# Attention scores from two float32r parts in 32 rows, on four row tiles of TensorE

**Trace summary.** How to read it: one execution, slowest core, us unless ns; L and a number is a source line. 1 busy time by engine, 2 the same in 40 slices (tenths; PEclk the granted TensorE clock), 3 DMA queues, 4 the chain that set the end, 5 groups by cost and what they waited for, 6 DMA issues and landing times.

```text
span 232.9 us, 7857 instructions
## 1 busy us (share of the span) xinstructions
PE 210.0 (90%) x2692; PEld 164.7 (71%) x2694; DVE 195.3 (84%) x583; ACT 159.5 (68%) x408; POOL 140.3 (60%) x350
## 2 busy tenths in 40 slices
PE   2885889988999999999999999998988996999973
PEld 1434567767888888888888888886776764788852
DVE  7896587888999899998999989988687467979992
ACT  2325057766778877778777787776776896688871
POOL 6756568756887888878788777885565435100000
PEclk9998599999999999999999999999999999799999
DMA  5966766787566666667656666665300000012214
GB/s 143 327 159 189 223 175 187 193 215 211 157 181 183 179 171 186 177 186 183 181 177 183 174 181 178 179 170 158 117 6 2 5 4 0 0 46 68 70 45 135
DMA packets 41927, 33.21 MB, mean 143 GB/s; under 512 B 28384, under 2 KB 36448, under 8 KB 41888
## 3 DMA queue, kind: packets, MB, share of 16 engines
q1 hardware_dynamic: 41456, 31.86, 49.1%
q10 hardware_dynamic: 432, 0.86, 1.1%
HBM read 23.92 MB, written 8.39 MB: 139 GB/s over the span
## 4 chain that ended last, share of the span: by engine, by line
PE 67%; SPq 10%; DVE 9%; DMA 7%; issue 3%; ACT 1%; POOL 0%; DVEq 0%; ACTq 0%; POOLq 0%
PE pO L810 13%; PE pS L780 11%; PE pT L793 10%; SPq L293 5%; PE pR L824 4%; PE pB L839 3%; PE pA L879 3%; DMA ka<-part_dram 2%; DMA qa<-nT 2%; SPq L289 2%; PE pA L887 2%; PE pA L880 2%; PE pB L832 2%; DVE nmax L578 2%; PE pO L923 2%
## 5 line engine op out<-in xcount | busy, mean ns | idle before, releaser
L578 DVE TENSOR_REDUCE nmax<-pS 128x4 f32<-128x512 f32 x128 | 86.4, 678 | 5.5 <-PE pS L780 4.8
L414 ACT ACTIVATE probs<-pT 128x512 f32<-128x512 f32 x128 | 76.9, 606 | 8.9 <-PE pT L793 4.6
L780 PE MATMUL pS<-ka,qa 96*128 96x128 bf16 x512 | 50.1, 222 | 3.1 <-DMA ka<-part_dram 2.7
L793 PE MATMUL pT<-qa,ka 128*128 128x128 bf16 x512 | 49.4, 219 | 2.6 <-DMA qa<-nT 2.4
L780 PEld LDWEIGHTS pS<-ka,qa 96*128 96x128 bf16 x512 | 33.2, 98 | 10.3 <-issue 5.9
L810 PE MATMUL pO<-probs,va 128*18 128x128 f32 x1024 | 40.5, 276 | 0.0
L793 PEld LDWEIGHTS pT<-qa,ka 128*128 128x128 bf16 x512 | 36.2, 98 | 4.8 <-DMA qa<-nT 3.1
L338 POOL TENSOR_TENSOR rstd<-ve,mhalf 128x1 f32<-128x1 f32 (+1 forms) x43 | 28.5, 663 | 13.8 <-DVE ve L607 13.6
L333 POOL TENSOR_SCALAR negmean<-mv 128x1 f32<-128x1 f32 (+1 forms) x43 | 10.0, 233 | 34.0 <-DVE mv L598 24.5
L810 PEld LDWEIGHTS pO<-probs,va 128*18 128x18 f32 x1024 | 22.5, 97 | 8.5 <-issue 4.8
L377 POOL TENSOR_TENSOR parts<-rest,zeros 128x256 bf16<-128x256 f32 x29 | 21.0, 724 | 1.0 <-DVE rest L696 1.0
(11 more groups left out here) (115 smaller groups left out, 460.2 us busy)
## 6 DMA issues: line engine op xcount, KB each, us to landing
qa<-part_dram SPq DMA_DIRECT2D x32, 288.0 KB
ka<-part_dram SPq DMA_DIRECT2D x96, 96.0 KB
part_dram<-parts SPq DMA_DIRECT2D x32, 192.0 KB, 2.8
ctx_sb<-ctxT SPq DMA_DIRECT2D x16, 128.0 KB, 3.9
out<-res SPq DMA_DIRECT2D x7, 256.0 KB, 2.3
xs<-x SPq DMA_DIRECT2D x2, 384.0 KB, 6.6
w_ffn<-W_ffn ACTq DMA_DIRECT2D x1, 514.5 KB, 7.0
qa<-nT SPq DMA_DIRECT2D x32, 12.0 KB
```

Source lines behind the costliest of these rows:

```text
L414: act.activation(probs[:, n % 2, u], pT[u % 2][:, :], ACT.Exp, scale=float(DK) ** -0.5).then_inc(exped, 1)
L578: dve.tensor_reduce(nmax[:, m % 2, u * QUAD:(u + 1) * QUAD], pS[u % 2][:, :].rearrange("p (h s) -> p h s", h=QUAD), AX.X, ALU.max, negate= ...
L780: mm = pe.matmul(pS[u % 2][:, j * P:(j + 1) * P], qa[0:MROW, n % RING, h], ka[0:MROW, n % RING, h], start=True, stop=True)
L793: mm = pe.matmul(pT[u % 2][:, j * P:(j + 1) * P], ka[:, n % RING, h], qa[:, n % RING, h], start=True, stop=True)
```

**Starting point.**

| | before |
|---|---|
| median of 3 runs | 233.59 us (232.43 to 234.03) |
| profiled execution, its own time | 234.77 us |
| span of the profiled execution | 232.9 us |
| busy share of PE, DVE, ACT, POOL | 90%, 84%, 68%, 60% |
| DMA queue of SP, share of 16 engines | 49.1%, 31.86 MB |
| chain that ended last | PE 67%, SP's queue 10%, DVE 9%, DMA 7% |

**Reference program.**

```python
def block(x, ctx):                       # 32 x 128 x 128 each
    x = x + tanh(g_xattn) * attn(layernorm(x), ctx, ctx)
    return x + tanh(g_ffn) * ffn(layernorm(x))

def attn(q, k, v):                       # per head h of 16, 8 columns each
    s = (q @ W_q[h].T) @ (k @ W_k[h].T).T / sqrt(8)
    return concat_h(softmax(s) @ (v @ W_v[h].T)) @ W_o.T + b_o

def ffn(x):                              # 128 -> 512 -> 128, weights rounded to -1, 0, 1
    return gelu(x @ ternary(W1).T + b1) @ ternary(W2).T + b2
```

**Modification.** q and k are split into two float32r parts. Their four products take 32 rows, and four units of four heads stand on the four row groups of TensorE. The parts are stored twice each by four transfers, and loaded by one transfer for q and one for k. The score products of two units of one entry and the transposed ones of two units of another are issued in turn. The maxima, in two float32r parts, are added to the transposed scores by a product with a tile of ones. One reduction and one exponential read two PSUM banks. The first layer norm runs on GpSimd.

```diff
-NPART = 3
-PROD = NPART * NPART * DK
-MROW = 96
+NPART = 2
+ROWS = NPART * NPART * DK
+SIDES = 2
+BEHIND = 2
+STORES = 4
+SIDE = H // SIDES
...
-        parts = sb("parts", [P, PRING, 2, NPART, P], BF16)
-        qa = sb("qa", [P, RING, H, P], BF16)
-        ka = sb("ka", [P, RING, H, P], BF16)
+        parts = sb("parts", [P, PRING, 2, NPART, P], F32R)
+        qk = sb("qk", [P, RING, 2, QUAD, P], F32R)
+        nm = sb("nm", [P, 2, QUAD * P], F32R)
+        add_rows = sb("add_rows", [P, P], F32R)
...
-        pS = [ps(f"pS{i}", [P, QUAD * P]) for i in range(2)]
-        pT = [ps(f"pT{i}", [P, QUAD * P]) for i in range(2)]
+        pSS = ps("pSS", [P, 2 * QUAD * P])
+        pTT = ps("pTT", [P, 2 * QUAD * P])
+        pS = [pSS[:, i * QUAD * P:(i + 1) * QUAD * P] for i in range(2)]
+        pT = [pTT[:, i * QUAD * P:(i + 1) * QUAD * P] for i in range(2)]
...
         @block.sync
-                    sp.dma_start(qa[MROW:MROW + NPART, m % RING], nT[:, m % 2]).then_inc(max_loaded[m % 2], 16)
+                    for i in range(NPART):
+                        sp.dma_start(nm[i:P:ROWS, m % 2].bitcast(F32),
+                                     nT[i * H:(i + 1) * H, m % 2].bitcast(F32)
+                                     ).then_inc(max_loaded[m % 2], 16)
...
-                    sp.dma_start(part_dram[m % RING].rearrange("w i r s -> r (w i) s"),
-                                 parts[:, m % PRING].rearrange("p w i s -> p (w i) s")
-                                 ).then_inc(parts_stored[m % RING], 16)
+                    for i in range(NPART):
+                        for w, rows in enumerate(("(j i k) u a s -> i (k u a) j s", "(i j k) u a s -> i (k u a) j s")):
+                            sp.dma_start(part_dram[m % RING, w].rearrange(rows, i=NPART, j=NPART)[i],
+                                         parts[:, m % PRING, w, i].bitcast(F32).unsqueeze(1).to_broadcast([P, NPART, P])
+                                         ).then_inc(parts_stored[m % RING], 16)
...
-                    qsrc = part_dram[m % RING, 0].rearrange("i (k h) s -> (i k) (h s)", k=DK)
-                    ksrc = part_dram[m % RING, 1].rearrange("j (k h) s -> k j (h s)", k=DK)
-                    sp.dma_start(qa[0:PROD, m % RING], qsrc.unsqueeze(1).to_broadcast([NPART * DK, NPART, H * P])
-                                 ).then_inc(aug_loaded[m % RING], 16)
-                    for i in range(NPART):
-                        rows = slice(i * NPART * DK, (i + 1) * NPART * DK)
-                        sp.dma_start(ka[rows, m % RING], ksrc).then_inc(aug_loaded[m % RING], 16)
+                    landed(sp, parts_stored, m, STORES)
+                    for w in range(2):
+                        sp.dma_start(qk[:, m % RING, w].bitcast(F32),
+                                     part_dram[m % RING, w].rearrange("r u a s -> u r (a s)")
+                                     ).then_inc(aug_loaded[m % RING], 16)
...
         @block.gpsimd
+                if live(m) and m >= FILL:
+                    pool.tensor_scalar(xh[:, m % 2], xs[:, m, :], negmean[:, s, 1:2], rstd[:, s, 1:2],
+                                       ALU.add, ALU.mult).then_inc(xh_made, 1)
...
         @block.scalar
-            def exp(n, u):
-                after(act, keyed, n, UNITS, u + 1)
-                act.activation(probs[:, n % 2, u], pT[u % 2][:, :], ACT.Exp, scale=float(DK) ** -0.5
-                               ).then_inc(exped, 1)
+            def exp(n, b):
+                after(act, keyed, n, SIDES, b + 1)
+                act.activation(probs[:, n % 2, 2 * b:2 * b + 2].rearrange("p u c -> p (u c)"), pTT[:, :], ACT.Exp,
+                               scale=float(DK) ** -0.5).then_inc(exped, 1)
...
         @block.vector
-            def row_max(m, u):
-                dve.tensor_reduce(nmax[:, m % 2, u * QUAD:(u + 1) * QUAD],
-                                  pS[u % 2][:, :].rearrange("p (h s) -> p h s", h=QUAD), AX.X, ALU.max,
-                                  negate=True).then_inc(reduced, 1)
+            def row_max(m, b):
+                dve.tensor_reduce(nmax[:, m % 2, b * SIDE:(b + 1) * SIDE], pSS[:, :].rearrange("p (h s) -> p h s", h=SIDE),
+                                  AX.X, ALU.max, negate=True).then_inc(reduced, 1)
...
         @block.tensor
+            def burst(m, n, b):
+                o = 1 - b
+                if live(m):
+                    if b == 0:
+                        landed(pe, aug_loaded, m, 2)
+                    after(pe, reduced, m - 1 + b, SIDES, o + 1)
+                if live(n):
+                    if o == 0:
+                        pe.wait_ge(rows_made, 1)
+                        landed(pe, max_loaded, n, NPART)
+                    after(pe, exped, n - 1 + o, SIDES, b + 1)
+                    for i in range(2):
+                        at = (2 * o + i) * ROWS
+                        pe.matmul(pT[i][:, :], add_rows[at:at + NPART, :], nm[at:at + NPART, n % 2], start=True, stop=False)
+                for a in range(QUAD):
+                    if live(m):
+                        for i in range(2):
+                            at = slice((2 * b + i) * ROWS, (2 * b + i + 1) * ROWS)
+                            mm = pe.matmul(pS[i][:, a * P:(a + 1) * P], qk[at, m % RING, 0, a], qk[at, m % RING, 1, a],
+                                           start=True, stop=True)
+                        if a == QUAD - 1:
+                            mm.then_inc(scored, 1)
+                    if live(n) and a >= BEHIND:
+                        keyed_products(n, o, a - BEHIND)
+                if live(n):
+                    for a in range(QUAD - BEHIND, QUAD):
+                        keyed_products(n, o, a)
...
             def period(n):
-                scores(n + 2, 0)
-                keyed_scores(n - 1, 2)
-                scores(n + 2, 1)
+                burst(n + 2, n - 1, 0)
                 project_out(n - 3)
-                keyed_scores(n - 1, 3)
                 probs_v(n - 1, 0)
                 turn_o(n - 2)
                 keep_warm(WARM_TURN.get(n, 0))
                 turn_xh(n + LEAD)
                 turn_max(n + 1)
-                scores(n + 2, 2)
-                keyed_scores(n, 0)
-                scores(n + 2, 3)
+                burst(n + 2, n, 1)
                 keep_warm(WARM_BEFORE.get(n, 0))
                 project(n + LEAD)
                 keep_warm(WARM_AFTER.get(n, 0))
-                keyed_scores(n, 1)
...
-    part_dram = nc.dram_tensor("part_dram", (RING, 2, NPART, P, P), BF16, kind="Internal").ap()
+    part_dram = nc.dram_tensor("part_dram", (RING, 2, ROWS, UNITS, QUAD, P), F32, kind="Internal").ap()
```

More of the change, by code:

```diff
@@ L52 @@
 OVERLAP = B + 1
-DPARTS = 3
 WARM_TURN = {-1: 5, 0: 3}
@@ L64 @@
 LN_EPS = 1e-5
-TWO_ONES = 1 + 0x3F80 / 2 ** 23
 ALU = mybir.AluOpType
@@ L154, in build @@
         xhT = sb("xhT", [D, 2, P])
-        parts = sb("parts", [P, PRING, 2, NPART, P], BF16)
-        rest = sb("rest", [P, 2, 2, P])
-        qa = sb("qa", [P, RING, H, P], BF16)
-        ka = sb("ka", [P, RING, H, P], BF16)
+        parts = sb("parts", [P, PRING, 2, NPART, P], F32R)
+        qk = sb("qk", [P, RING, 2, QUAD, P], F32R)
+        nm = sb("nm", [P, 2, QUAD * P], F32R)
+        add_rows = sb("add_rows", [P, P], F32R)
         va = sb("va", [P, RING, PAIRS, 2, VSTEP])
         nmax = sb("nmax", [P, 2, H])
-        nrest = sb("nrest", [P, 2, 2, H])
-        npart = sb("npart", [P, 2, P // H, H], BF16)
+        npart = sb("npart", [P, 2, NPART, H], F32R)
         zeros = sb("zeros", [P, 2 * P])
-        pairs = sb("pairs", [P, 2 * P])
-        nT = sb("nT", [NPART * H, 2, P], BF16)
+        nT = sb("nT", [NPART * H, 2, P], F32R)
         probs = sb("probs", [P, 2, UNITS, QUAD * P])
@@ L185, in build @@
         pB = ps("pB", [P, 4 * P])
-        pAb = pA[:, P:2 * P].bitcast(BF16)
         def proj_bank(m):
@@ L210, in build @@
             sem("ident_zero"), sem("ident_made"), sem("identb_made"), sem("consts_made"))
-        pool_pad, dve_pad, act_pad, pairs_made = sem("pool_pad"), sem("dve_pad"), sem("act_pad"), sem("pairs_made")
+        rows_made = sem("rows_made")
         va_zero, va_made, pO_made = sem("va_zero"), sem("va_made"), sem("pO_made")
@@ L221, in build @@
         reduced, bn1_done, mv1_done = sem("reduced"), sem("bn1_done"), sem("mv1_done")
-        xh_made, rest_made, rden_made, on_made = sem("xh_made"), sem("rest_made"), sem("rden_made"), sem("on_made")
+        xh_made, rden_made, on_made = sem("xh_made"), sem("rden_made"), sem("on_made")
         x2_made, bn2_done, mv2_done, stats_made = sem("x2_made"), sem("bn2_done"), sem("mv2_done"), sem("stats_made")
@@ L227, in build @@
             sem("xh_copied"), sem("v_copied"), sem("first_made"), sem("xh2_rounded"))
-        nsplit, negated, rstd_made, mid_made, parts_made, xh2_made = (
-            sem("nsplit"), sem("negated"), sem("rstd_made"), sem("mid_made"), sem("parts_made"), sem("xh2_made"))
```

(134 more changed lines are left out.)

**Outcome.** Change in run time: +41.0%.

The changed kernel takes 329.41 us, median of 4 runs (327.58 to 329.7), against 233.81 us before: the ratio is 1.410, with a 95% interval of 1.402 to 1.418. The profiled execution took 329.7 us, with a span of 327.9 us and a mean granted TensorE clock of 0.73 (before 0.98). Where runs of one kernel lie further apart in what follows, the longest has the lowest TensorE clock, and the fastest is the one compared.

A forecast was written before the change was run, and what follows sets the result against it. The prediction took four DMA engines carrying the new loads to bound the kernel: 233.6 + 32 x (7.8 - 4.9) = about 326 us, with a range of 228 to 375 us.

The forecast's parts named there:

- The main step: New loads of part_dram: outer dimension 4 in DRAM puts each on four engines, which carry 172,000 bytes per entry.
- Two of its signs: Transfers: issue takes 0.80 or 0.66 us for 24 or 8 outer rows, 0.37 for 128; pieces are longer.
- the faster rate of an engine: Four DMA engines of the loads: about 22 GB/s each, not the 17.8 GB/s of the middle.
- The size of the term: Period per entry, set by the four engines: 7.8 us in place of 4.9, over 32 entries.
- The other side: Loads spread over all 16 engines, transfers hidden, period about 4.6 us, giving 224 us; chance 0.25 faster by over 1%.

**Why the prediction was right.**

The forecast was 326 us in a range of 228 to 375 us, and slower at a chance of 0.68; the kernel took 329.4 us.

- **The main step held: the new loads run on few engines, and these set the pace.** The prediction read each transfer as split by its outer dimension, and so gave each of four engines 128 KB of loads per entry. With only the loads' view changed, so that the same bytes were read as 128 contiguous rows, the time fell from 329.4 to 245.5 us in the fastest run (258.9 in the median), and the last load was issued at 174.0 us where it had been 240.4. In the kernel before, reading ka as 2 by 12 rows where it was 8 by 3, and nothing else, took the time from 235.6 to 340.2 us. The records of single packets give the counts: with the contiguous loads there are 12 more packets of 4 bytes per load (16 - 4), with ka read as 2 by 12 there are 6 fewer (8 - 2), and in the changed kernel exactly four of the loads' packets were under way for 51% of the time from 60 to 160 us. By an estimate from the packets' times these four engines were busy for 99% of it. The Trainium skill, "DMA: Bandwidth & Descriptors", section "Why a DMA increments its semaphore by 16 and not by 1", states that the count of engines is the largest number up to 16 that divides the outermost sizes of both sides. By it that is 4 here, 16 for the contiguous rows and 2 for ka read as 2 by 12, and the packet counts of these runs agree.
- **Two of its signs were weak.** It took the split from the time that an issue takes. The median issue was 544 ns for the loads by 4 rows and 466 for those by 128, but 657 for ka by 8 and 600 by 2: the issue time does not order the kernels by the number of engines. And it chose the faster rate of an engine because the pieces would be longer; the loads' pieces became shorter (4 KB to 2 KB), and only those of the stores became longer (256 to 512 bytes). The rate that it chose was near for another reason: most bytes of the four engines are those of loads, whose 2 KB packets took 84 ns (24.4 GB/s), where the 256-byte packets of the old stores took 18 ns (14.2 GB/s).
- **The size of the term was off, and another cost filled the gap.** The prediction took 22 GB/s per engine, 7.8 us per entry and 93 us in all. Measured were 23.8 GB/s, 7.2 us and 76 us up to the last load. The other 19 us came behind the last load, where the changed kernel spent 39 us at half clock with TensorE busy throughout. With the contiguous loads the same kernel passed from its last load to the end in 69.7 us at a clock of 0.98, where the changed kernel took 87.5: some 18 us. The prediction had no term for the clock. With spare products that kept the clock up, the changed kernel took 317.0 us, 12 us less, with the time of these products in it. That the sum came out within 4 us is in part luck.
- **The other side was mis-sized.** The prediction said that with loads on all engines the period would fall to VectorE's, about 4.6 us, and the time to 224 us. With such loads and full clock the period was 4.87 us, against 4.90 before, with TensorE busy 50.00 of 50.00 us. The four row tiles shorten the score products only from 1.90 to 1.65 us per entry, other products of TensorE take the gain back, and VectorE, which did get shorter, was not the limit. No run with the loads spread was faster than the kernel before: the lowest time was 242.6 us.
- **The rivals.** The bytes as such were not too many: the contiguous loads moved them at 225 GB/s where the changed kernel moved 155. The small transfer of the maxima, which the chain of waits names with 16% of the span, was only the one that stood last in line: issued on a queue of its own it freed the kernel by 5 us (324.2 us). TensorE's low clock was not the main cause either: at 1.00 through the middle the last load was still issued at 233.2 us.

The main cause of the slowdown is thus the load's view "r u a s -> u r (a s)", whose outermost size of 4 confines 512 KB per entry to four DMA engines: 7.2 us per entry where TensorE needs 4.9. Spreading the loads took back 84 of the 96 us in the fastest run, 71 in the median. That run lost its remaining 10 us before the last load (174.0 us, where it was 164.4), and from 45 to 60 us it was at half clock. With the loads spread and six spare products in each of four early periods, the fastest run still took 6.6 us more than the kernel before. How this remainder divides between the clock and, for example, the issue of eight transfers per entry in place of six was not separated.

**What to carry to other kernels.**

Before a transfer is reshaped, look at the outermost size of both of its sides: the view that put a loop of 4 outside confined the loads to four engines and cost most of 96 us. A mean DMA share of 0.48 did not show that four engines were full. Two things in a trace did: the count of its 4-byte packets, and how many of the load's packets were under way at once. If every stretch moves the same GB/s whatever the compute engines do, as 155 GB/s here, suspect a limit of the transfers, even at a low share. When the chain names a small transfer that lands late, look at what stands ahead of it in its queue before moving it.

**What the runs showed of the hardware.**

- A packet had a fixed time and a time by its bytes. The median was 9 ns for 4 bytes, 18 for 256, 27 for 512, 46 for 1024, 84 for 2048 and 159 for 4096 (256 and 4096 in the kernel before, the others in the changed kernel). An estimate from these six: 9 ns, and then about 27 GB/s. The 84 ns were the same whether a load ran on four engines or on 16.
- So the rate of a busy engine depended on its mix of packets: 23.8 GB/s in the changed kernel and 23.7 with ka on two engines, where the loads' 2 and 4 KB packets carry most bytes. The 17.8 GB/s that the mean share gave in the middle of the kernel before includes its many packets of 256 bytes, 14.2 GB/s each by their 18 ns.
- Where the engines of a transfer were full, the issue of transfers took longer: the median issue of qa rose from 803 to 3222 ns when ka was confined to two engines, with no edit of qa itself, and a store of the changed kernel took up to 2431 ns where 489 was the median.
- TensorE's clock stayed at 0.50 (1.2 GHz) from 45 to 95 us of the changed kernel although the engine was busy 48.58 of 50.00 us, and again for 39 us in which it was never idle. Ahead of both stretches it had waited for transfers: it was busy 1.80 of 5.00 us from 40 to 45 us, and 2.94 of 5.00 from 225 to 230. With eight spare products of 128 rows and 512 columns per period the clock was 0.85 in the first stretch and 1.00 after it.
